# Moving the feed-forward work of three query chunks into and around the attention loop of a decoder layer

## The chip, the cores and the metric

One core of one Trainium2 chip. The time is device microseconds of one execution of the program. The kernel before was run three times for it, and once more under the profiler. TensorE (PE in the rows, its weight loads PEld), VectorE (DVE), ScalarE (ACT), GpSimd (POOL) and SyncE (SP) each work through their own instructions in order.

## The reference, cut to what matters

A decoder layer on 2048 tokens of 256 channels, in three blocks, each followed by a layer norm: an RWKV-style mixing, a cross attention over 1601 context rows, and this feed-forward layer, the part that is moved:

```python
h = bit_linear(x, w1)                    # 256 -> 1024 channels, per-token rounding, ternary w1
h = depthwise_conv1d(h.transpose(0, 2, 1), conv_w, conv_b)   # 3 taps along the tokens
h = silu(h.transpose(0, 2, 1))
y = bit_linear(h, w2)                    # 1024 -> 256, rounded with the token's largest |h|
x = _layernorm(x + y)
```

The convolution reads one token on either side, so the last column of a chunk of tokens needs the first of the next chunk. The second rounding needs, for each token, the largest absolute value over all 1024 hidden channels.

## The kernel before, in words

The program is written engine by engine, with semaphores between them. The mixing block comes first and isn't touched. Then the cross attention goes over 4 query chunks of 512 tokens (j, `NCH`), each in 13 tiles of 128 context rows (k, `KT`), so 52 steps n = 13 j + k (`NX`). One step is: TensorE makes the scores of tile n (`scores`, 5 matmuls of 512 columns into bank 6 or 7), ScalarE takes the exponential (L590) and a 16-bit copy (L594), GpSimd makes the low part (L427), and TensorE multiplies the weights of tile n - 2 with the values (`weigh`, 12 matmuls of 257 columns into banks 0 to 3). Scores n need the exponential of n - 2.

Beside this loop other products go through banks 4 and 5 in turn. `bank_uses` writes their order out by hand: a table from the spot (n, h) to a list of uses, h = 0 between the scores and `weigh`, h = 1 behind `weigh`. In each engine `bank_step` works through the uses of a spot. In chunks 0 to 2 the uses are the next chunk's queries ("zT", "qk"), the largest scores ("peak", 16 of them, which VectorE reduces at L887) and "shift"; "xqT" transposes the rounded input of the feed-forward layer, "wmean" is the mean of its weights, "hidden" is one tile of 128 hidden channels by 512 tokens: four matmuls, a ScalarE activation with the middle tap (L525), two VectorE operations for the outer taps (L700). In the last chunk `bank_uses` has the hidden tiles of chunks 0 and 1, eight each, two per step.

The ternary weights are made in chunk 2: w1 on GpSimd (`ternary`, L414 to L418), w2 on VectorE (three passes, and the sum L1080). When a chunk is done, VectorE normalises it and rounds it in the next chunk's steps 1 to 5 (`pv_out`, `pv_moments`, `x2_out`, `quantise_scales`, `quantise_rows`), ScalarE and GpSimd split it at step 6 (`xq_high` L541, L432).

Behind the attention comes the rest of the feed-forward layer: hidden tiles of chunks 2 and 3, 1024 tokens at a time (L623), silu and absolute value of all four chunks (L614 to L634), the running maximum on VectorE (L1107, L1114), the scale of each token through TensorE (L1434, L1441) and ScalarE (L638), the scaling of 32 tiles shared by VectorE (L1134) and GpSimd (L441), the rounding on ScalarE (`round_hidden`, L644), the product with w2 (`through_w2`), then the residual, moments and last norm, chunk by chunk (L700, L706, L680), and the output DMA.

## Time and profile before

| | |
|---|---|
| three runs | 627.6, 628.39 and 629.4 us, median 628.39 us |
| the profiled execution | 631.02 us, of which the span from first to last instruction is 629.2 us |
| mean granted TensorE clock | 0.908 |
| busy in the span | PE 73%, DVE 78%, ACT 53%, POOL 47% |
| first scores of chunk 0 / last product with the values | 301.7 us / 507.2 us |

The table is read from the bottom: the attention loop takes 205.5 us, what stands behind it 122.0 us. No engine is busy all the time, so the order of the waits decides.

### The profile page before, as it was taken

What the parts mean: (1) busy time and instruction counts of PE and PEld (TensorE: products, weight loads), DVE (VectorE), ACT (ScalarE), POOL (GpSimd) and SP (SyncE); (2) the same over time, 40 slices, a digit from 0 to 9 for tenths busy, and PEclk for the clock granted to TensorE, in tenths of its full rate; (3) what the DMA queues carried; (4) which work ended last, traced back from release to release, by engine and by line L of the source; (5) the groups of instructions that cost most, each with busy time, mean ns of one, the idle gap of its engine ahead of it and who ended that gap; (6) DMA issues with size and microseconds to landing.
All of it is one profiled execution on the core that took longest, in us unless ns stands there. A gap on an engine that the chain in (4) does not pass through costs nothing.

```text
span 629.2 us, 7574 instructions
## 1 busy us (share of the span) xinstructions
...
## 2 busy tenths in 40 slices
...
GB/s 292 253 1 168 0 2 0 2 0 1 1 34 2 0 2 0 2 133 1 2 1 1 2 0 1 2 1 1 1 1 1 2 2 0 0 0 0 2 6 128
DMA packets 13290, 16.39 MB, mean 26 GB/s; under 512 B 1728, under 2 KB 11073, under 8 KB 13252
## 3 DMA queue, kind: packets, MB, share of 16 engines
...
## 4 chain that ended last, share of the span: by engine, by line
DVE 42%; PE 32%; ACT 10%; issue 8%; POOL 7%; DMA 1%; ACTq 0%; DVEq 0%; POOLq 0%
PE ps L1190 30%; DVE reg L700 11%; DVE reg L1134 3%; DVE reg L887 3%; DVE stats L706 3%; POOL reg L401 2%; DVE xres L700 2%; DVE reg L1114 2%; DVE reg L696 2%; DVE xres L697 2%; POOL reg L335 2%; DVE reg L697 2%; ACT reg L469 2%; ACT xres L680 1%; ACT reg L560 1%
## 5 line engine op out<-in xcount | busy, mean ns | idle before, releaser
L1190 PE MATMUL ps<-reg 128*128 128x512 f16 (+2 forms) x892 | 203.9, 387 | 25.9 <-ACT reg L567 8.7
L1190 PEld LDWEIGHTS ps<-reg 128*128 128x128 f16 (+2 forms) x892 | 113.8, 130 | 113.8 <-ACT reg L567 13.8
L427 POOL TENSOR_TENSOR reg<-reg 128x512 f16<-128x512 f32 x52 | 62.3, 1199 | 138.3 <-ACT reg L594 136.9
L1190 PE MATMUL ps<-vals,reg 128*128 128x257 f16 (+1 forms) x624 | 79.6, 278 | 0.3 <-POOL reg L427 0.3
L1190 PE MATMUL ps<-reg,keysT 128*128 128x512 f16 (+1 forms) x260 | 68.9, 400 | 0.8 <-ACT reg L519 0.8
L590 ACT ACTIVATE reg<-ps,reg 128x512 f32<-128x512 f32 x52 | 35.6, 685 | 62.3 <-PE ps L1190 62.2
L1190 PEld LDWEIGHTS ps<-vals,reg 128*128 128x128 f16 (+1 forms) x624 | 60.4, 99 | 18.4 <-issue 1.3
L441 POOL TENSOR_TENSOR reg<-reg 128x512 f32<-128x512 f32 x17 | 29.9, 1793 | 63.4 <-ACT reg L638 63.4
L887 DVE TENSOR_REDUCE reg<-ps 128x1 f32<-128x512 f32 x64 | 33.9, 567 | 28.9 <-PE ps L1190 28.7
L700 DVE SCALAR_TENSOR_TENSOR reg<-ps,reg 128x512 f32<-128x512 f32 x64 | 43.0, 673 | 15.4 <-issue 7.5
L700 DVE SCALAR_TENSOR_TENSOR reg<-ps,ffc,reg 128x511 f32<-128x511 f32 (+2 forms) x56 | 45.6, 823 | 9.6 <-ACT reg L525 7.2
L700 DVE SCALAR_TENSOR_TENSOR reg<-ps,cols,reg 128x512 f32<-128x512 f32 x64 | 47.4, 740 | 6.8 <-PE ps L1190 4.3
L401 POOL TENSOR_TENSOR reg<-reg 128x512 f32<-128x512 f32 x32 | 37.7, 1178 | 25.5 <-DVE reg L958 24.7
L407 POOL TENSOR_TENSOR reg<-reg 128x512 f32<-128x512 f32 x32 | 46.9, 1465 | 2.6
L370 POOL TENSOR_SCALAR reg<-reg 128x512 f32<-128x512 f32 x64 | 39.3, 614 | 13.6 <-ACT reg L549 7.7
L1190 PE MATMUL ps<-reg,w1q 128*128 128x512 f16 (+1 forms) x160 | 33.9, 351 | 14.8 <-DVE reg L700 13.2
L560 ACT ACTIVATE reg<-reg 128x512 f32<-128x512 f32 x32 | 20.1, 627 | 45.6 <-DVE reg L700 45.6
L958 DVE TENSOR_TENSOR_SCAN reg<-reg,ps 128x513 f32<-128x513 f32 x32 | 40.6, 1269 | 0.0
L961 DVE TENSOR_TENSOR_SCAN reg<-reg,ps 128x513 f32<-128x513 f32 x32 | 40.1, 1253 | 0.0
L549 ACT ACTIVATE reg<-ps,cols 128x512 f32<-128x512 f32 x32 | 21.9, 686 | 32.4 <-PE ps L1190 32.3
L1190 PEld LDWEIGHTS ps<-reg,keysT 128*128 128x128 f16 (+1 forms) x260 | 26.0, 103 | 28.8 <-issue 6.7
L1190 PE MATMUL ps<-keysT,reg 128*128 128x512 f16 (+1 forms) x128 | 29.7, 341 | 9.6 <-DVE reg L887 8.2
...
## 6 DMA issues: line engine op xcount, KB each, us to landing
...
```

Source lines behind the costliest of these rows:

```text
L370: eng.tensor_scalar(tile, tile, EXP_HI, EXP_LO, ALU.min, ALU.max).then_inc(S[sem], 1)
L401: eng.tensor_tensor(eu_b[:, s], cum_e[:, c, 0:CH], eu_b[:, s], ALU.add).then_inc(S["b_out"], 1)
L407: eng.tensor_tensor(euv_a[:, u % NG], cum_ev[:, c, 0:CH], euv_a[:, u % NG], ALU.add).then_inc(S["a_out"], 1)
L427: eng.tensor_tensor(p16[1][:, s], p32[:, s], p16[0][:, s], ALU.subtract).then_inc(S["p_lo"], 1)
L441: eng.tensor_tensor(h, h, sbc[:, j * CH:(j + 1) * CH], ALU.mult).then_inc(S["m_pool"], 1)
L560: eng.activation(er_d[:, s2], er_d[:, s2], ACT.Ln).then_inc(S["l_out"], 1)
L590: eng.activation(p32[:, s], ps[:, SCORE_BANK + n % 2], ACT.Exp, bias=ln64, scale=1 / PS).then_inc(S["p_out"], 1)
L700: return eng.scalar_tensor_tensor(out=out, in0=in0, scalar=scalar, in1=in1, op0=op0, op1=op1, **kw)
L887: eng.tensor_reduce(peak[:, t, kc:kc + 1], ps[:, bank, 0:KEY_CHUNKS[kc][1]], AX_X, ALU.max).then_inc(S[f"bank{bank}_read"], 1)
L958: eng.tensor_tensor_scan(cum_e[:, c], e_lead[:, u % 2], unread, cum_e[:, c, CH:CH + 1], ALU.add, ALU.bypass).then_inc(S["cume_out"], 1)
L961: eng.tensor_tensor_scan(cum_ev[:, c], ev_lead[:, u % 2], unread, cum_ev[:, c, CH:CH + 1], ALU.add, ALU.bypass).then_inc(S["cumev_out"], 1)
L1190: return eng.matmul(out_, lhsT, rhs, start=start, stop=stop, skip_group_check=loose)
```

## The change

Three of the four chunks' feed-forward work is spread differently. Chunk 0's runs in attention chunk 2 up to its maximum and scales, and is scaled, rounded and multiplied with w2 in attention chunk 3. Chunk 1's runs in attention chunk 3 up to its scales. Chunk 2's hidden tiles are made in the last four steps, the rest behind the attention, as is all of chunk 3. Hidden tiles 0 to 2 of a chunk come in the two last steps of the chunk before. The last column's silu is made apart, from an exponential. The weights' mean moves to chunk 0 and the ternary weights to chunk 1. Silu runs on 8 tiles at once, the absolute value on 4, the maximum is a tree of three operations (`largest`). Behind the attention all 8 banks go round. "hm" and "spread" stand for what L1434 and L1441 did; `scale_tile` is on GpSimd, but for four tiles of chunk 3.

The core of the diff (lines of the old tail that go away are left out):

```diff
+TAIL = NX + 2
...
+    def put(n, h, *uses):
+        plan.setdefault((n, h), []).extend(uses)
+    put(KT - 2, 0, ("wmean", 0, 0))
+    late = [(-2, 0), (-1, 0), (-1, 1), (0, 0), (0, 1), (1, 1), (2, 0), (2, 1)]
+    for j in range(2):
+        for c, (k, h) in enumerate(late):
+            put((j + 2) * KT + k, h, ("hidden", j, c))
+    for c, (k, h) in enumerate([(-4, 0), (-3, 1), (-2, 1), (-1, 0), (-1, 1), (0, 0), (0, 1), (0, 1)]):
+        put(NX + k, h, ("hidden", 2, c))
+    for j in range(2):
+        put((j + 2) * KT + 9, 1, ("edge", j, 0))
+        put((j + 2) * KT + 11, 1, ("hm", j, 0))
+        put((j + 2) * KT + 12, 1, ("spread", j, 0))
+    for h in range(2):
+        put((NCH - 1) * KT + 10 + h, 0, ("w2", 0, h))
+        put(TAIL, 0, ("w2", 1, h))
+        put(TAIL + 1, 0, ("xqT", NCH - 1, h))
+        put(TAIL + 10, 0, ("w2", 2, h))
+        put(TAIL + 13, 0, ("w2", 3, h))
+    put(TAIL + 1, 1, ("edge", 2, 0))
     for c in range(CT):
...
         table[spot] = []
         for use in plan[spot]:
...
+            if spot[0] >= TAIL:
+                bank = (6 + m) % 8
+                m += 1
+            else:
+                bank = FREED[n % 6] if spot[0] < 0 else 4 + n % 2
...
+                if part == 0:
+                    if i == 0:
+                        used(eng, "read", ("wmean", 0, 0))
+                    eng.tensor_scalar(wrnd[:, q], w1raw[:, q], ffs[:, 4:5], RND, ALU.mult, ALU.add).then_inc(S["w_step"], 1)
+                    eng.wait_ge(S["w_step"], 2 * i + 1)
+                    eng.tensor_scalar(wrnd[:, q], wrnd[:, q], RND, 1.0, ALU.subtract, ALU.min).then_inc(S["w_step"], 1)
+                else:
+                    eng.wait_ge(S["w_step"], 2 * i + 2)
+                    eng.tensor_scalar(w1q[:, :, :].rearrange("p k n -> p (k n)")[:, q], wrnd[:, q], -1.0, None, ALU.max).then_inc(S["w_tern"], 1)
+            def scale_tile(j, c):
+                if c in (0, VECTOR_TILES):
+                    used(eng, "read", ("spread", j, 0))
+                eng.tensor_tensor(hc[j][:, c], hc[j][:, c], sbc[:, j % 2], ALU.mult).then_inc(S["m_pool"], 1)
...
+                if n == 0:
+                    eng.memset(minus16, -RND16).then_inc(S["minus_ready"], 1)
+                if j == 1 and k < 8:
+                    ternary(k // 2, k % 2)
...
+                if j == NCH - 1 and k < CT:
+                    scale_tile(0, k)
+            for j in (1, 2):
+                for c in range(CT):
+                    scale_tile(j, c)
+            for c in range(VECTOR_TILES, CT):
+                scale_tile(3, c)
...
                     elif kind == "hidden":
...
+                        if i == 0 and j == 1:
+                            eng.wait_ge(S["w_tern"], 4)
+                        if i == 0 and j == 2:
...
+                        eng.activation(hc[j][:, i], ps[:, bank], ACT.Identity, bias=ffc[:, i, 3:4],
                                        scale=ffc[:, i, 1:2]).then_inc(S["a_mid"], 1)
+                    elif kind == "spread":
+                        if j >= 2:
+                            eng.wait_ge(S["m_pool"], CT * (j - 1))
+                        eng.activation(sbc[:, j % 2], ps[:, bank], ACT.Copy).then_inc(S[f"bank{bank}_read"], 1)
...
+            def silu(j, part=0, parts=1):
+                cs = slice(CT // parts * part, CT // parts * (part + 1))
+                eng.wait_ge(S["conv_done"], j + 1 + part)
+                eng.activation(hc[j][:, cs], hc[j][:, cs], ACT.Silu).then_inc(S["silu_done"], 1)
+            def absolute(j, part):
+                cs = slice(CT // 2 * part, CT // 2 * (part + 1))
+                eng.wait_ge(S["silu_done"], j + 1 + (part if j == NCH - 1 else 0))
+                if j:
+                    eng.wait_ge(S["tree_done"], j)
+                eng.activation(habs[:, cs], hc[j][:, cs], ACT.Abs).then_inc(S["abs_done"], 1)
+            def round_hidden(j, part):
+                cs = slice(CT // 2 * part, CT // 2 * (part + 1))
+                if j < NCH - 1:
+                    eng.wait_ge(S["m_pool"], CT * j + CT // 2 * (part + 1))
+                elif part == 0:
+                    eng.wait_ge(S["m_dve"], 1)
+                    used(eng, "filled", ("w2", 0, 1))
+                else:
+                    eng.wait_ge(S["m_pool"], CT * NCH - VECTOR_TILES)
+                if j == 2 and part == 0:
+                    eng.wait_ge(S["pv_ps"], NX)
+                eng.activation(n16[j][:, cs], hc[j][:, cs], ACT.Copy, bias=RND16).then_inc(S["n_ready"], 1)
...
+                if 2 <= j < NCH:
+                    if k == 6:
+                        silu(j - 2)
+                        eng.preload_act_table_set("natural_log_exp_and_others")
+                    if k in (7, 8):
+                        absolute(j - 2, k - 7)
+                    if k == 10:
+                        eng.wait_ge(S["col_sum"], j - 1)
+                        eng.activation(ecol[:, 2], ecol[:, 1], ACT.Exp, scale=-1.0).then_inc(S["col_exp"], 1)
+                if j == NCH - 1 and k in (5, 9):
+                    round_hidden(0, k // 9)
+                bank_step((n, 0))
+                bank_step((n, 1))
             seeds(0, TPC, "x2_var", "x2_seed", NCH - 1)
...
+            out_seeds(0)
+            round_hidden(1, 0)
+            round_hidden(1, 1)
+            silu(2)
             xq_high(NCH - 1)
...
+            absolute(2, 0)
+            bank_step((TAIL + 1, 0))
+            absolute(2, 1)
+            eng.wait_ge(S["col_sum"], 3)
+            eng.activation(ecol[:, 2], ecol[:, 1], ACT.Silu).then_inc(S["col_exp"], 1)
             for c in range(CT):
...
+                bank_step((TAIL + 2 + c, 0))
+                bank_step((TAIL + 2 + c, 1))
+                if c == 5:
+                    silu(3, 0, 2)
+                    absolute(3, 0)
+            out_rows(0)
+            silu(3, 1, 2)
+            absolute(3, 1)
             eng.preload_act_table_set("natural_log_exp_and_others")
...
+            round_hidden(2, 0)
+            round_hidden(2, 1)
+            out_seeds(1)
+            out_rows(1)
+            bank_step((TAIL + 12, 0))
+            round_hidden(3, 0)
+            round_hidden(3, 1)
+            for j in (2, 3):
+                out_seeds(j)
+                out_rows(j)
         @block.vector
...
+                        y, h = hc[j][:, i], ps[:, bank]
+                        eng.wait_ge(S["a_mid"], CT * j + i + 1)
...
+            def finish_conv(j, part=0, parts=1):
+                cs = slice(CT // parts * part, CT // parts * (part + 1))
+                used(eng, "read", ("hidden", j, cs.stop - 1))
+                if j:
+                    first = hc[j][:, cs, 0]
+                    last = eng.tensor_tensor(first, first, edge[:, j - 1, cs, 0], ALU.add)
+                if j < NCH - 1:
+                    last = eng.tensor_copy(ecol[:, 0], hc[j][:, :, CH - 1])
+                last.then_inc(S["conv_done"], 1)
+            def largest(j):
+                eng.wait_ge(S["abs_done"], 2 * (j + 1))
+                then(eng.tensor_tensor(habs[:, 0:4], habs[:, 0:4], habs[:, 4:8], ALU.max))
+                then(eng.tensor_tensor(habs[:, 0:2], habs[:, 0:2], habs[:, 2:4], ALU.max))
+                eng.tensor_tensor(hmax[:, j % 2], habs[:, 0], habs[:, 1], ALU.max).then_inc(S["tree_done"], 1)
+            def last_column(j):
+                eng.wait_ge(S["col_exp"], j + 1)
+                y = hc[j][:, :, CH - 1]
+                if j < 2:
+                    then(ts(ecol[:, 2], ecol[:, 2], 1.0, ALU.add))
+                    then(eng.reciprocal(ecol[:, 2], ecol[:, 2]))
+                    then(eng.tensor_tensor(y, ecol[:, 1], ecol[:, 2], ALU.mult))
+                else:
+                    then(eng.tensor_copy(y, ecol[:, 2]))
+                eng.wait_ge(S["tree_done"], j + 1)
+                eng.tensor_reduce(hmax[:, j % 2, CH - 1:CH], y, AX_X, ALU.max, apply_absolute_value=True).then_inc(S["hmax_done"], 1)
...
+                        used(eng, "read", ("wmean", 0, 0))
                         then(ts(w2raw, w2raw, ffs[:, 5:6], ALU.mult, RND, ALU.add))
...
+                    ts(ffc[:, :, 0:3], ffc[:, :, 0:3], ffs[:, 2:3], ALU.mult, 1 / XS, ALU.mult).then_inc(S["taps"], 1)
+                if 2 <= j < NCH:
+                    if k == 2:
+                        bank_step((n, 1))
+                        finish_conv(j - 2)
+                    if k == 9:
+                        largest(j - 2)
+                    if k == 11:
+                        last_column(j - 2)
+                if n == NX - 1:
+                    out_moments(0)
+                if not (2 <= j < NCH and k == 2):
+                    bank_step((n, 1))
+                if n == NX:
+                    finish_conv(2)
             x2_out(NCH - 1)
...
             eng.tensor_tensor(xqh[:, 1], xq32, xqh[:, 0], ALU.subtract).then_inc(S["xq_lo"], 1)
...
+            bank_step((TAIL, 0))
+            out_moments(1)
+            bank_step((TAIL + 1, 1))
+            for c in range(4):
+                bank_step((TAIL + 2 + c, 0))
+            finish_conv(3, 0, 2)
+            largest(2)
+            last_column(2)
+            for c in range(4, CT):
+                bank_step((TAIL + 2 + c, 0))
+                bank_step((TAIL + 2 + c, 1))
+            finish_conv(3, 1, 2)
+            out_scale(1)
+            for half in range(2):
+                c = CT // 2 * half
+                eng.wait_ge(S["abs_done"], 7 + half)
+                then(eng.tensor_tensor(habs[:, c:c + 2], habs[:, c:c + 2], habs[:, c + 2:c + 4], ALU.max))
+                if half == 0:
+                    used(eng, "filled", ("hm", 1, 0))
+                    then(eng.tensor_tensor(hmax[:, 1], habs[:, 0], habs[:, 1], ALU.max))
+                else:
+                    then(eng.tensor_tensor(habs[:, c], habs[:, c], habs[:, c + 1], ALU.max))
+                    eng.tensor_tensor(hmax[:, 1], hmax[:, 1], habs[:, c], ALU.max).then_inc(S["hmax_done"], 1)
+            bank_step((TAIL + 11, 0))
+            used(eng, "read", ("spread", 3, 0))
+            for c in range(VECTOR_TILES):
+                last = eng.tensor_tensor(hc[3][:, c], hc[3][:, c], sbc[:, 1], ALU.mult)
+            last.then_inc(S["m_dve"], 1)
+            bank_step((TAIL + 10, 0))
+            out_moments(2)
+            out_scale(2)
+            bank_step((TAIL + 13, 0))
+            out_moments(3)
+            out_scale(3)
...
+            bank_step((TAIL, 0))
+            eng.wait_ge(S["pv_read"], TPC * NCH)
+            for i in range(1, 14):
+                bank_step((TAIL + i, 0))
...
```

In the product with w2 of the new plan ("w2", twice per chunk) two token tiles are done per use, with 9 matmuls of 256 columns each, as in `through_w2`. "hm" is four transposes of the maximum, "spread" four matmuls of a scale column against the identity.

## Rows read from the trace of the kernel before

**Rows 1.** Stretches: us; busy PE, PEld, DVE, ACT, POOL; granted clock; DMA share, GB/s

```profile
301.70:341.90 40.20, 37.46 (x252) 22.64 (x251) 28.29 (x67) 22.76 (x39) 13.94 (x12) 0.99 0.00 1
343.60:392.30 48.70, 44.30 (x306) 27.75 (x304) 28.01 (x80) 26.84 (x42) 17.36 (x15) 0.96 0.00 1
392.30:447.00 54.70, 45.60 (x303) 27.97 (x302) 38.34 (x77) 25.24 (x38) 37.30 (x27) 0.94 0.00 1
447.00:507.20 60.20, 51.42 (x352) 31.00 (x350) 39.92 (x102) 32.29 (x47) 18.86 (x15) 0.97 0.01 1
507.20:629.20 122.00, 44.87 (x256) 29.29 (x256) 102.80 (x200) 73.21 (x79) 30.24 (x19) 0.68 0.05 18
```

**Rows 2.** Waits of PE in chunks 1 to 3, us 340 to 507

```profile
PE ps L1190 <- DVE reg L700: 8.5, 5, 2.8
PE ps L1190 <- DVE reg L887: 6.1, 3, 3.8
PE ps L1322 <- DVE reg L898: 3.3, 1, 3.3
```

**Rows 3.** Timeline of ACT in the attention: start, duration, instruction, idle before

```profile
346.05 0.69 ACT L590 ACTIVATE reg<-ps,reg 128x512 f32<-128x512 f32 x1 [1.06 <-PE ps L1190]
...
348.46 0.69 ACT L590 ACTIVATE reg<-ps,reg 128x512 f32<-128x512 f32 x1 [1.06 <-PE ps L1190]
...
486.82 0.69 ACT L590 ACTIVATE reg<-ps,reg 128x512 f32<-128x512 f32 x1 [0.24 <-PE ps L1190]
...
490.95 0.69 ACT L590 ACTIVATE reg<-ps,reg 128x512 f32<-128x512 f32 x1 [0.24 <-PE ps L1190]
```

**Rows 4.** Groups of instructions by form, us 290 to 507

```profile
L427 POOL TENSOR_TENSOR reg<-reg 128x512 f16<-128x512 f32 x52 | 62.3, 1199 | 138.3 <-ACT reg L594 136.9 <-PE ps L1190 1.2
...
L594 ACT ACTIVATE reg<-reg 128x512 f16<-128x512 f32 x52 | 32.7, 630 | 1.6
...
L700 DVE SCALAR_TENSOR_TENSOR reg<-ps,ffc,reg 128x511 f32<-128x511 f32 x32 | 23.6, 748 | 7.9 <-ACT reg L525 7.2
...
L525 ACT ACTIVATE reg<-ps,ffc 128x512 f32<-128x512 f32 x16 | 12.3, 773 | 14.0 <-PE ps L1190 13.9
...
L1080 DVE TENSOR_REDUCE w2sum<-w2q 128x256 f16<-128x2048 f16 x1 | 3.7, 3719 | 0.0
```

**Rows 5.** Timeline of PE in chunk 1

```profile
366.42 0.24 PE L1190 MATMUL ps<-keysT,reg 128*128 128x65 f16 x2 [1.96 <-DVE reg L887]
366.50 2.32 PE L1190 MATMUL ps<-vals,reg 128*128 128x257 f16 x12
...
371.44 1.49 PE L1190 MATMUL ps<-vals,reg 128*128 128x257 f16 x12
```

**Rows 6.** Groups of instructions by form, us 505 to 629.2

```profile
L441 POOL TENSOR_TENSOR reg<-reg 128x512 f32<-128x512 f32 x17 | 29.9, 1793 | 63.4 <-ACT reg L638 63.4
L1134 DVE TENSOR_TENSOR reg<-reg 128x512 f32<-128x512 f32 x15 | 22.0, 1536 | 0.0
...
L644 ACT ACTIVATE reg<-reg 128x4096 f16<-128x4096 f32 x4 | 14.5, 3617 | 14.4 <-DVE reg L1134 10.6 <-POOL reg L441 3.7
...
L1107 DVE TENSOR_TENSOR reg<-reg 128x1024 f32<-128x1024 f32 x8 | 9.7, 1218 | 2.8 <-ACT reg L618 2.7
...
L614 ACT ACT_TABLE_LOAD x1 | 1.3, 1283 | 0.0
```

**Rows 7.** The chain behind the attention in order of time: start, duration, what

```profile
518.88 1.06 ACT reg L541
...
556.06 1.13 PE ps L1434 x4
...
623.77 0.60 ACT xres L680
```

**Rows 8.** Timeline of PE, product with w2 of chunk 3: start, duration

```profile
605.72 1.75 PE L1190 MATMUL ps<-w2q,reg 128*128 128x256 f16 x8 [2.01 <-ACT reg L644]
...
611.21 0.27 PE L1190 MATMUL ps<-w2sum,reg 128*128 128x256 f16 x1
```

384 lines of the change are left out of this document (130 added, 254 removed).

## The prediction

> **What bounds the kernel now.** I read the busy time by stretch first [rows 1]. The four attention chunks take 40.2, 48.7, 54.7 and 60.2 us, though each has the same 13 steps, and the rest 122.0 us. In the attention TensorE is busy for 37.5 to 51.4 us of each chunk, the other engines far less: it sets the pace, less what it waits for. Behind the attention VectorE is busy for 102.8 of 122.0 us and TensorE for 44.9, at a mean granted clock of 0.68. So the change moves work from a stretch that VectorE and ScalarE bound into one that TensorE bounds. Work moved there costs TensorE's own part, plus every wait that a queue in order hands to TensorE.
>
> Next the waits of TensorE [rows 2]: 8.5 us for the convolution's second tap, 6.1 us for the reduction of the peaks, 3.3 us before "shift". All are VectorE being late. The ScalarE timeline gives the step: plain steps are 2.41 us apart, steps with two hidden tiles 4.13 us where nothing else is in VectorE's queue [rows 3]. A hidden tile then costs 0.86 us. In the fourth chunk 16 of them, two transposes and the edge took 60.2 where 13 plain steps take 31.3, which is 1.6 to 1.7 us a tile: half of it is waiting.
>
> Last the chain behind the attention: quantised rows reach ScalarE at 518.88, 11.7 us after the last product [rows 1, 7], the first maximum is transposed at 556.06, the last norm starts at 623.77 and the span ends 5.4 us later.
>
> **The change, part by part.** Times are of the profiled execution, whose span is 629.2 us and whose own time 631.02 us, 2.6 us above the median of the runs.
>
> Chunk 0 gains the mean of the weights: one small product and its read between two peaks, +0.5 us, an estimate. The bound below is 0, as it stands where TensorE waits anyway, the one above 1.
>
> Chunk 1 gains the ternary weights, which made chunk 2 busier by 19.9 us on GpSimd and 10.3 on VectorE, and 6.0 us longer than chunk 1 [rows 1]. I give chunk 1 the price that they had there, less 1.0 us because VectorE's rounding now overlaps GpSimd's part less: 53.7, +5.0 us. Three hidden tiles of chunk 0 also land here, in steps 11 and 12; they fill the place of the 3.3 us wait behind the weights' sum of 3.7 us [rows 2, 4]. GpSimd must make a low part of 1.2 us per step [rows 4] and 2.5 us of ternary work, 3.7 against a step of 2.41. In four plain steps it falls 5 us behind, of which the lag of two steps and the longer steps from 3 on absorb all, by my walk. If not, up to 3 us.
>
> Chunk 2 sheds that work and starts from chunk 1's 48.7, less 0.5 for the mean. What is added, walked along the queues:
> - Tiles 3 to 7 in steps 0 to 2: 4.3 us, and 1.5 us since tile 5's taps queue behind the moments of the chunk before.
> - At step 6 ScalarE gets two table loads of 1.28 and a silu of 3.6 us, as many columns as the rounding [rows 6]: a block of 6.2 us. The step itself lasts 7.1 us because the peaks wait there, so the block delays the next exponential by only 1.8. The absolute values follow, 1.9 us each, in steps 7 and 8, where ScalarE has 1.3 us of its own and a transposed copy of 1.0; that copy of step 8 then holds a bank: 1.4 us of waiting.
> - At step 9 the maximum tree keeps VectorE for 4.3 us (2048, 1024 and 512 columns at 1.22 us per 1024 [rows 6]); TensorE reaches the held bank a step later: 1.5 us.
> - The edge product 0.9; chunk 1's tile 0, 0.9; the chain last column, maximum, transposes: a wait of 2.0 and 1.1 of work [rows 7]; two tiles 1.7; spread 1.1 and 0.5 of waiting.
> Sum 48.2 + 16.9 = 65.1. The wait of 2.0 us may cost clock: behind a wait of 1.96 us the twelve products of one step took 2.32 us instead of 1.49, and the granted clock of such stretches falls [rows 1, 5]; 0.9 us for it, half of what that place lost. 66.0 us, +11.3.
>
> Chunk 3 is walked afresh, without peaks. TensorE's own work: 12 scores and 15 products with the values 32.9 (2.41 shared out by columns, 5 x 512 to 12 x 257, is 1.09 and 1.32), 13 tiles 11.2, w2 for chunk 0 in four token tiles 4.0 (nine matmuls of 256 columns each, where a hidden tile's four of 512 take 0.86), edge, maximum and spread 3.1, transposes 0.9: 52.1. Its waits: 1.6 in steps 0 to 2. At step 5 a rounding of 1.9 and at step 6 the split and the block of 6.2 stand in ScalarE, with plain steps of 2.41 beside them instead of a long one: 2.9 for the low part of the rounded rows, 1.4 for the exponential of step 7, and 6.4 for the second transposed copy, which stands behind both absolute values; the hidden tile of step 9 needs it. Then 1.3 and 1.2 for banks and the maximum, 0.9 at the spread, 2.6 where chunk 0's moments stand before tiles 4 to 7. Together 18.3, and 0.9 for the clock: 71.3, +11.1. VectorE (some 45 us) and GpSimd (16 low parts and scalings, under 30 us) are covered.
>
> The attention so grows by 0.5 + 5.0 + 11.3 + 11.1 = 27.9 us.
>
> Behind the attention, times from its last product. Two convolutions and one norm more stand before the rounding: rows ready at 14.4, not 11.7. ScalarE is at chunk 1's rounding, a table load and the silu of chunk 2 until 15.2, so the split comes at 16.3, the transposes and copies end at 20.5. Edge and the first tile of chunk 3 at the low clock: 23.4. Four tiles of taps at 1.5 us (two of 0.75 [rows 4]) until 30.1, tree and last column 35.3, transposes 36.4. The tile c = 5 stands behind them in TensorE, and ScalarE's silu behind that tile: 38.1. Silu, absolute value, two tiles, a copy, chunk 0's norm, silu and absolute value again (1.9 per 2048 columns), a table load: 52.1. Rounding of chunk 2 waits for GpSimd's 8 scalings: 56.2. Chunk 1's seeds and scale, which VectorE waits for, 57.6. Chunk 3's tree 62.3, its maximum, scales and spread 66.4. Four scalings on GpSimd at 1.7 beside VectorE's (1.79 and 1.54 in rows 6): 73.2. Rounding 76.0, product with w2 5.8 [rows 8]: 81.8. Residual, moments, seeds and scale 4.3, an estimate from twelve operations of some 0.4 us: 86.1. Norm and output 5.4 [rows 7]: 91.5 us. That is 30.5 us less than 122.0. I bound it by 85 (silu not held by the tile) and 100 (taps and trees slowed by GpSimd as in rows 6).
>
> Sum: 27.9 - 30.5 = -2.6 us, a span of 626.6; in its own time 628.4. Scaled to the median, 628.39 x 626.6 / 629.2 = 625.8. A measurement of this kernel tells 0.3%, 1.9 us, from no change.
>
> The table loads are where a rule speaks against the change. The four new ones cost 1.28 us each in the sum, and in the row no gap stands behind such a load [rows 6]. The Trainium skill (ScalarE: Activation LUTs, What ACT_TABLE_LOAD costs) puts a drain of about 1.38 us beside each switch; by it the sum would be 5.5 us more.
>
> **The rivals.**
> - Forecast: both sides nearly cancel, 616 to 633. Chance 0.42.
> - The waits inside the attention overlap. Chunk 2 had 9.1 us without TensorE busy [rows 1], and the hidden tiles fill it: +16 instead of +27.9. For it: tiles at 0.86 us in undisturbed steps [rows 3]. Against: the fourth chunk paid 1.6. 613.5. Chance 0.24.
> - Slower: ScalarE's block at steps 6 to 8 starves TensorE in chunks 2 and 3, and TensorE falls to the lower of its two levels, 1.2 GHz, for the steps that follow. Three steps of 2.41 at half clock cost 7 us more per chunk, 14 together: 639. It decides if the wait of 6.4 us in chunk 3 and the one of 2.0 us in chunk 2 are followed by slow work as the 1.96 us wait was [rows 5], and if ScalarE isn't the bound there anyway, as my walk has it. The Trainium skill (TensorE: Matmul & The Clock Gate, The HAM clock gate) says that an idle array falls back to half clock. Chance 0.18.
> - Each of the four new table loads holds ScalarE for as long again behind it: 1.3 us by the row [rows 6], four times, 5.1 us if all of it reaches TensorE: 631. No gap in the trace speaks for it. The Trainium skill's drain (ScalarE: Activation LUTs, What ACT_TABLE_LOAD costs) is this case. Chance 0.06.
> - The tail is the long bound, 100 us: 634. Here GpSimd's sixteen scalings or the order tile, maximum, tile hold ScalarE. Chance 0.10.
> Range 608 to 642: it reaches from the second case with 5 us of its bounds to the third with 3. Of the forecast's 0.42, 0.26 lies more than 0.3% below before, 0.10 within 0.3% and 0.06 above. Faster: 0.26 + 0.24 = 0.50; within 0.3%: 0.10; slower: 0.06 + 0.18 + 0.06 + 0.10 = 0.40.
>
> **What would show it.** The last product with the values near 535 us, the end some 91 us later; stretches of about 41, 54, 66 and 71 us. Exponentials of steps 6 and 7 of chunk 3 over 8 us apart, with ScalarE's table loads between them. A wait of TensorE for the transposed copy before chunk 2's first hidden tile. Behind the attention VectorE waits for the seeds of chunk 1. Wrong would be attention chunks 2 and 3 under 60 us each, or a granted clock under 0.9 there, or an end more than 100 us behind the last product.

## The result, and the profile after

The changed kernel takes 639.42 us (median of 4 runs, 638.22 to 640.17) where the one before took 628.0 on the same chip: ratio 1.018, interval [1.015, 1.020], 11 us slower. Predicted were 625.8 us. Measured again in a later set it came to 1.015 [1.010, 1.020]. The profiled execution has a span of 638.4 us. Set by set the kernel before measured 628.0 to 631.8 us, so below I compare ratios within a set and stretches of the traces.

A stretch runs from the first exponential of a chunk to that of the next; the last one runs from the last product with the values to the end. View: windows of the changed kernel; columns as in [rows 1].

```profile
302.20:344.10 41.90, 39.56 (x265) 23.93 (x264) 29.94 (x72) 24.12 (x41) 14.35 (x14) 0.99 0.00 1
344.10:400.40 56.30, 47.38 (x316) 28.80 (x314) 41.73 (x80) 29.22 (x46) 36.27 (x27) 0.94 0.00 1
400.40:468.60 68.20, 54.22 (x378) 32.41 (x377) 47.32 (x105) 41.71 (x54) 18.61 (x14) 0.97 0.00 1
468.60:545.50 76.90, 60.17 (x388) 37.60 (x388) 45.49 (x89) 44.04 (x53) 36.02 (x29) 0.87 0.00 1
545.50:638.40 92.90, 34.27 (x213) 22.40 (x212) 58.07 (x145) 48.33 (x55) 17.98 (x14) 0.68 0.07 23
```

| stretch | before | predicted | after | off by |
|---|---|---|---|---|
| chunk 0 | 41.9 | 42.4 | 41.9 | -0.5 |
| chunk 1 | 48.7 | 53.7 | 56.2 | +2.5 |
| chunk 2 | 54.7 | 66.0 | 68.2 | +2.2 |
| chunk 3 | 60.1 | 71.3 | 77.0 | +5.7 |
| behind | 122.0 | 91.5 | 92.8 | +1.3 |

(41.9 is the distance of the exponentials; the window of 40.2 in [rows 1] leaves 1.7 us out.) The tail gave back what it should, 29.2 us for 30.5. The attention grew by 37.9 us, not by 27.9. So the 10 us beyond the forecast went into three chunks of attention, more than half of them into the last. Which waits it was, from the view of TensorE's waits, us 300 to 545 (engine, line, what it waited for: us in total, times, longest):

```profile
PE ps L1277 <- DVE reg L950: 12.5, 6, 4.5
PE ps L1277 <- DVE reg L763: 8.2, 7, 2.2
PE ps L1277 <- ACT reg L565: 8.1, 3, 5.5
PE ps L1417 <- POOL reg L477: 5.4, 1, 5.4
```

The taps (L763, L700 before) cost what they did in [rows 2]. The maxima of the scores (L950) cost 12.5 us, with one wait of 4.5, where the kernel before has 7.8 us over the same chunks (L887). New are 8.1 us for ScalarE's copies of the transposed rows (L565), and one wait of 5.4 for GpSimd's low part of the rounded rows (L477).

Finer still: the distances between exponentials, worked out from ScalarE's timeline of both kernels, step by step.

```
step     0-1 1-2 2-3 3-4 4-5 5-6 6-7  7-8 8-9 9-10 10-11 11-12 12-0
chunk 1
 before  2.4 2.4 3.2 3.1 5.6 3.7  7.1 3.3 3.3 4.7  4.5   3.6   1.7
 after   2.4 2.4 3.7 3.0 5.6 3.7 10.4 4.7 3.7 3.3  3.3   5.7   4.2
chunk 2
 before  2.4 2.4 3.3 3.0 5.6 3.7  9.0 3.3 3.3 4.7  3.8   6.8   3.4
 after   4.6 3.3 6.3 4.6 5.5 3.7  9.0 4.0 4.0 4.1  5.8   7.1   6.3
chunk 3
 before  2.4 2.4 4.5 5.8 5.9 5.8  8.3 4.6 4.1 6.1  2.9   3.2
 after   4.3 3.3 7.8 2.6 2.4 3.1 12.3 4.0 3.9 7.0  5.7   5.7
```

Two numbers stand out: 10.4 for 7.1 in chunk 1 and 12.3 in chunk 3, both between the exponentials of steps 6 and 7. Chunk 2's growth lies where hidden tiles stand (steps 0 to 4 and 12) and at steps 10 and 11.

In chunk 3 ScalarE's timeline shows the place (start, duration, instruction, idle before):

```profile
491.93 0.67 ACT L685 ACTIVATE reg<-ps,reg 128x512 f32<-128x512 f32 x1
...
496.92 1.06 ACT L595 ACTIVATE reg<-reg 128x1024 f16<-128x1024 f32 x1 [3.67 <-DVE reg L759]
498.00 1.28 ACT L641 ACT_TABLE_LOAD   x1
499.29 3.62 ACT L641 ACTIVATE reg<-reg 128x4096 f32<-128x4096 f32 x1
502.93 1.28 ACT L703 ACT_TABLE_LOAD   x1
504.22 0.69 ACT L685 ACTIVATE reg<-ps,reg 128x512 f32<-128x512 f32 x1
```

The exponential of step 6 is at 491.93. ScalarE then waits 3.67 us for VectorE's rounded rows, splits them, loads a table, makes the silu, loads a table: the next exponential is at 504.22. TensorE meanwhile (its timeline):

```profile
500.32 1.01 PE L1417 MATMUL ps<-ident,reg 128*128 128x128 f16 x8 [5.36 <-POOL reg L477]
501.13 2.34 PE L1277 MATMUL ps<-reg,keysT 128*128 128x512 f16 x5
503.27 2.12 PE L1277 MATMUL ps<-vals,reg 128*128 128x257 f16 x12
...
512.38 1.86 PE L1277 MATMUL ps<-reg,w1q 128*128 128x512 f16 x4 [5.46 <-ACT reg L565]
514.03 2.79 PE L1277 MATMUL ps<-vals,reg 128*128 128x257 f16 x12
```

It stands 5.36 and 5.46 us, and behind both waits it is at half clock: scores 2.34 us instead of 1.24, products with the values 2.79 instead of 1.49. A third wait, of 2.21 us for the taps at 538.51, has half clock behind it too: the products at 540.05 take 2.49 us.

In chunk 1 it is VectorE that is late. VectorE's timeline, and then GpSimd's in the same microseconds:

```profile
363.17 2.42 DVE L760 TENSOR_SCALAR reg<-xres,qsc 128x256 f32<-128x256 f32 x4
...
366.35 2.91 DVE L759 TENSOR_SCALAR reg<-reg,qsc 128x256 f32<-128x256 f32 x4
...
370.51 3.12 DVE L760 TENSOR_SCALAR reg<-reg 128x2048 f32<-128x2048 f32 x1
```

```profile
367.70 0.72 POOL L451 TENSOR_SCALAR reg<-reg,ffs 128x512 f32<-128x512 f32 x1
368.50 1.93 POOL L453 TENSOR_SCALAR reg<-reg 128x512 f32<-128x512 f32 x1
370.43 2.12 POOL L477 TENSOR_TENSOR reg<-reg 128x1024 f16<-128x1024 f32 x1
```

The four products of 256 columns with the scale, at 366.35, take 2.91 us; the kernel before took 1.14 for them. The pass over w2 at 370.51 takes 3.12 us, where the first pass of the same size took 1.28 at 343.38. TensorE's wait of 4.5 us, which ends at 369.9, is for the maxima behind the rounding.

### The profile page after: what moved, and what is told of

Its sections match the earlier page's. It is cut to its first block, busy times and chain, and to the rows that moved or that the text cites. A ratio compares the mean times of both kernels' runs of the same rounds, so it can differ in the third digit from the quotient of the medians.

```text
span 638.4 us, 7765 instructions
## 1 busy us (share of the span) xinstructions
PE 471.5 (74%) x2659; PEld 281.7 (44%) x2659; DVE 474.1 (74%) x909; ACT 338.7 (53%) x481; POOL 299.4 (47%) x280
## 4 chain that ended last, share of the span: by engine, by line
DVE 36%; PE 30%; ACT 14%; issue 12%; POOL 6%; DMA 1%; ACTq 0%; DVEq 0%; POOLq 0%
PE ps L1277 29%; DVE reg L763 12%; DVE reg L950 2%; DVE xres L760 2%; POOL reg L437 2%; POOL reg L371 2%; DVE reg L759 2%; DVE stats L769 2%; DVE xres L763 2%; ACT reg L513 2%; DVE reg L760 1%; ACT reg L641 1%; ACT reg L575 1%; ACT reg L614 1%; ACT reg L621 1%
## 5 line engine op out<-in xcount | busy, mean ns | idle before, releaser
L470 POOL TENSOR_TENSOR reg<-reg 128x512 f16<-128x512 f32 x52 | 63.8, 1228 | 153.2 <-ACT reg L689 151.0
L1277 PE MATMUL ps<-vals,reg 128*128 128x257 f16 (+1 forms) x624 | 82.0, 283 | 0.0
L763 DVE SCALAR_TENSOR_TENSOR reg<-ps,ffc,reg 128x511 f32<-128x511 f32 x64 | 47.2, 748 | 44.5 <-ACT reg L575 43.3
L1277 PEld LDWEIGHTS ps<-vals,reg 128*128 128x128 f16 (+1 forms) x624 | 62.2, 101 | 20.6 <-issue 3.1
L462 POOL TENSOR_TENSOR reg<-reg 128x512 f32<-128x512 f32 x28 | 36.7, 1337 | 59.3 <-ACT reg L580 59.3
L950 DVE TENSOR_REDUCE reg<-ps 128x1 f32<-128x512 f32 x64 | 34.0, 567 | 27.9 <-PE ps L1277 27.6
L763 DVE SCALAR_TENSOR_TENSOR reg<-ps,reg 128x512 f32<-128x512 f32 x64 | 43.1, 675 | 14.9 <-issue 7.5
L763 DVE SCALAR_TENSOR_TENSOR reg<-ps,cols,reg 128x512 f32<-128x512 f32 x64 | 47.5, 742 | 6.9 <-PE ps L1277 4.4
L1277 PE MATMUL ps<-reg,w1q 128*128 128x512 f16 (+1 forms) x224 | 40.0, 315 | 16.9 <-DVE reg L763 7.4
L1277 PE MATMUL ps<-w2q,reg 128*128 128x256 f16 x128 | 23.0, 343 | 36.4 <-issue 36.4
L437 POOL TENSOR_TENSOR reg<-reg 128x512 f32<-128x512 f32 x32 | 37.8, 1180 | 25.4 <-DVE reg L1036 24.7
L443 POOL TENSOR_TENSOR reg<-reg 128x512 f32<-128x512 f32 x32 | 46.9, 1465 | 2.6
L575 ACT ACTIVATE reg<-ps,ffc 128x512 f32<-128x512 f32 x32 | 24.8, 774 | 34.4 <-PE ps L1277 33.0
L1039 DVE TENSOR_TENSOR_SCAN reg<-reg,ps 128x513 f32<-128x513 f32 x32 | 40.2, 1255 | 0.0
```

Of the source, the lines that this page charges most:

```text
L437: eng.tensor_tensor(eu_b[:, s], cum_e[:, c, 0:CH], eu_b[:, s], ALU.add).then_inc(S["b_out"], 1)
L443: eng.tensor_tensor(euv_a[:, u % NG], cum_ev[:, c, 0:CH], euv_a[:, u % NG], ALU.add).then_inc(S["a_out"], 1)
L462: eng.tensor_tensor(hc[j][:, c], hc[j][:, c], sbc[:, j % 2], ALU.mult).then_inc(S["m_pool"], 1)
L470: eng.tensor_tensor(p16[1][:, s], p32[:, s], p16[0][:, s], ALU.subtract).then_inc(S["p_lo"], 1)
L575: eng.activation(hc[j][:, i], ps[:, bank], ACT.Identity, bias=ffc[:, i, 3:4], scale=ffc[:, i, 1:2]).then_inc(S["a_mid"], 1)
L763: return eng.scalar_tensor_tensor(out=out, in0=in0, scalar=scalar, in1=in1, op0=op0, op1=op1, **kw)
```

## The experiments

Sixteen kernels, in the order in which they build on each other; all but the first differ from the changed kernel by what is said. Chunk stretches and waits are those of each run's own profile, and a difference in brackets is to the first profile of the changed kernel.

**The changed kernel again.**

> The changed kernel itself, run beside the next three so that they have it on the same chip. Both theories: ratio to the kernel before 1.015 to 1.020; stretches from the first exponential of chunk 0 on 41.9, 56.2, 68.2, 77.0, 92.8 us.

Ratio 1.015 [1.010, 1.020]; 41.9, 55.9, 68.2, 77.1, 92.6 us, span 636.2. Its first exponential is at 300.4, that of the first profile at 302.2: the untouched front of the kernel varies by 1.8 us, so spans alone are good to 2 us. The stretches agree to 0.3 us here, but other profiles show more. Chunk 0 took 42.7 to 42.9 us in four runs below that don't touch it (no table loads, ternary apart, filler, tail order), and the run that changes only the tail has 55.3 us in chunk 1 and 69.3 in chunk 2. So one stretch of one profile is good to about 1 us.

**Without ScalarE's block.**

```diff
-                        silu(j - 2)
-                        eng.preload_act_table_set("natural_log_exp_and_others")
+                        eng.wait_ge(S["conv_done"], j - 1)
+                        eng.activation(hc[j - 2][:, 0, 0:1], hc[j - 2][:, 0, 0:1], ACT.Copy).then_inc(S["silu_done"], 1)
```

> Leaves out the silu of chunks 0 and 1 (a one-column copy in its place) and the four table loads around it, 6.2 us of ScalarE per chunk. My theory: in attention chunk 3 this block is what holds the second transposed copy (a TensorE wait of 5.5 us) and part of the low clock after it, and in chunk 2 it costs two waits of 1.3 us; 9 to 13 us less than the changed kernel, 626 to 630 us. Rival, the added TensorE work and the taps set the pace and the block lies beside them: at most 3 us less, 636 or more.

Ratio 1.001 [0.999, 1.003]. Chunk 2 took 67.0 us (-1.2), chunk 3 71.4 (-5.6), the rest as it was. The step from exponential 6 to 7 went from 12.3 to 5.9 us in chunk 3 and from 9.0 to 5.5 in chunk 2, where step 10 to 11 then took 2.0 more. The block is 6.2 us of ScalarE in both chunks. In chunk 2, where VectorE's maxima stretch the steps, a fifth of it is on the path. In chunk 3 it is 4.4 us up to the exponential of step 12; the other 1.2 lie behind that, where the wait of 2.21 us for the taps is the same as in the changed kernel but full clock follows it. Together the two chunks gave 6.8 us, less than the 9 to 13 expected and more than the rival's 3.

**The block without table loads.**

```diff
+                        eng.activation(hc[j - 2], hc[j - 2], ACT.Copy).then_inc(S["silu_done"], 1)
```

(for the same two lines)

> Left out: the silu of chunks 0 and 1 is a copy of the same size, and with it the four table loads inside the attention go; nothing else changes. Theory (a table load costs its own 1.28 us and no more): ScalarE's block in the middle of chunks 2 and 3 is shorter by 2.6 us each; chunk 2 shrinks by 0.5 us (its block costs 1.2 in all), chunk 3 by 2.0 to 2.6 of 77.0. Rival (the engine drains behind each load, by about as long as the load again): chunk 3 shrinks by 4 to 5.5 us, nearly all of the 5.6 that the block costs there, and a gap shows between the load and the next instruction in the trace of the changed kernel.

Ratio 1.008 [1.005, 1.010]. Chunk 2 67.4 (-0.8), chunk 3 74.0 (-3.1 beside the 77.1 of the same set). That is above the 2.0 to 2.6 of the theory and below the rival's 4; two loads are 2.56 us by themselves. No gap shows behind a load: 498.00 + 1.28 is 499.28, and the silu starts at 499.29. The copy takes as long as the silu, 3.60 us for 3.62. The extra 0.5 us I can't place, but up to the exponential of step 12 the chunk is 2.7 us shorter than in the first profile of the changed kernel and 3.0 shorter than in the second, so it may be no more than the difference between two profiles.

**Without the scaling on GpSimd.**

```diff
-                    scale_tile(0, k)
+                    eng.tensor_tensor(hc[0][:, k, 0:1], hc[0][:, k, 0:1], sbc[:, 0, 0:1], ALU.mult).then_inc(S["m_pool"], 1)
```

> Leaves out GpSimd's scaling of chunk 0's eight tiles in attention chunk 3 (one column each in its place). My theory: it slowed the normalisation and rounding of chunk 2 on VectorE (one group of four took 4.05 us for 1.4), so the rows reach ScalarE 3 to 4 us late and TensorE waits 5.4 us for their low part; 3 to 5 us less, 634.5 to 636.5 us, the wait for the low part near 2 us. Rival, that wait is made by ScalarE and the later wait for the second copy takes up whatever is gained: within 1.5 us.

Ratio 1.007 [1.004, 1.010]. Chunk 3 73.6 (-3.4), nothing else moved. ScalarE's timeline in that run:

```profile
491.64 0.67 ACT L687 ACTIVATE reg<-ps,reg 128x512 f32<-128x512 f32 x1
...
493.28 1.06 ACT L597 ACTIVATE reg<-reg 128x1024 f16<-128x1024 f32 x1 [0.31 <-DVE reg L761]
494.36 1.28 ACT L643 ACT_TABLE_LOAD   x1
```

The split of the rows comes 1.64 us behind the exponential of step 6 instead of 4.99. VectorE's timeline, its four normalisations of 256 columns, first in the changed kernel, where GpSimd scales beside them, then here, where GpSimd makes only its low parts of the exponentials:

```profile
485.14 4.05 DVE L760 TENSOR_SCALAR xres<-xres,mv,lnw 128x256 f32<-128x256 f32 x4
```

```profile
484.93 2.22 DVE L762 TENSOR_SCALAR xres<-xres,mv,lnw 128x256 f32<-128x256 f32 x4
```

**Without both.**

> Left out: the silu of chunks 0 and 1 with its four table loads (a one-column copy stands for it) and chunk 0's scaling in chunk 3 (one column for each tile), both at once. Alone they shortened chunk 3 by 5.6 and 3.4 us of 77.0. Theory (two waits one behind the other, each with its own price): together 8 to 9 us, chunk 3 at 68 to 69. Rival (both delays end in the same wait, that for the rounded rows' transposes and the copies behind): together no more than 6 to 6.5 us, chunk 3 at 70.5 to 71.

Chunk 3 68.2 (-8.8), chunk 2 67.0, ratio 0.997 [0.995, 1.000]. 5.6 and 3.4 add up to 9.0, and up to the exponential of step 12, where the clock behind the last wait plays no part, it is 8.5 for 4.4 and 3.4: two delays one behind the other, not one wait seen twice. The step from exponential 6 to 7 went from 12.3 to 2.7 us.

**The clock behind the waits.**

```diff
+                        if j == 2 and i == 0:
+                            for _ in range(18):
+                                mm(ps[:, bank], keysT[:, 0, 0:P], keysT[:, 0, 0:CH], True, True)
                         eng.wait_ge(S["xq_lo"], j + 1)
```

and 20 of them before the first hidden tile of chunk 2.

> Adds 18 matrix products of 128x128 by 512 on TensorE ahead of its wait for chunk 2's rounded rows, and 20 ahead of the first hidden tile of chunk 2, each about 0.22 us, written to a bank that the next real product overwrites. Theory (the waits' price includes the half clock behind them): the scores and weighings behind the two waits take 1.1 and 0.9 us a step less, chunk 3 shrinks by 1.5 to 3 us. Rival (the clock is no part of the price; ScalarE's and VectorE's queues set the step): chunk 3 stays within 0.7 us, since what TensorE gains in clock it waits away for the next exponential. If the fillers last longer than the waits they add up to 2 us.

Ratio 1.015 [1.011, 1.020]. Chunk 3 78.1 us (+1.0), the tail 91.2 (-1.6); up to the exponential of step 12 the chunk is as long as before, 61.8 us for 61.9, so the two differences only shift the border between them. The first filler left 3.0 us of waiting, and the scores behind it took 2.34 us as before. The second worked:

```profile
507.76 4.49 PE L1277 MATMUL ps<-keysT 128*128 128x512 f16 x20 [1.96 <-ACT reg L565]
512.09 1.03 PE L1277 MATMUL ps<-reg,w1q 128*128 128x512 f16 x4
512.95 1.49 PE L1277 MATMUL ps<-vals,reg 128*128 128x257 f16 x12
```

Behind it tile and products are at full clock, and the step from exponential 9 to 10 took 4.8 us instead of 7.0. The next one took 7.8 instead of 5.7. What the clock gave was waited away a step later: TensorE waits 1.64 us instead of 0.29 for the edge, which VectorE makes behind the tree. There the half clock isn't what costs. Nor is it at the first wait: ScalarE's timeline of the changed kernel has no idle time from the split at 496.92 to the end of the hidden tile's activation at 515.94, so until then ScalarE sets the pace.

**Without the tree.** `largest` of chunks 0 and 1 is one copy of 512 columns.

> Left out: for chunks 0 and 1 the tree of largest absolute values over the hidden tiles (three VectorE passes, 4.2 us together) is one copy of 512 columns, 0.7 us or less. Theory (the transposes of the largest values wait 2.1 us for the tree in chunk 2, and the half clock behind the wait costs about as much again): chunk 2 shrinks by 2 to 4 us of 68.2, chunk 3 by 0 to 1. Rival (VectorE's maxima of the next queries set chunk 2's pace anyway): chunk 2 shrinks by under 1 us.

Ratio 1.003 [1.000, 1.005]. Chunk 2 64.8 (-3.4), as the theory had it; chunk 3 74.0 (-3.0), where it had 0 to 1. TensorE's timeline around the maximum in chunk 2, first the changed kernel, then this one:

```profile
459.56 0.63 PE L1432 MATMUL ps<-ident,reg 128*128 128x128 f32 x4 [2.08 <-DVE reg L1143]
460.03 2.17 PE L1277 MATMUL ps<-reg,keysT 128*65 128x512 f16 x5
461.99 1.82 PE L1277 MATMUL ps<-reg,w1q 128*128 128x512 f16 x4
```

```profile
457.37 0.63 PE L1435 MATMUL ps<-ident,reg 128*128 128x128 f32 x4 [2.08 <-DVE reg L1146]
457.84 1.24 PE L1280 MATMUL ps<-reg,keysT 128*65 128x512 f16 x5
458.92 1.03 PE L1280 MATMUL ps<-reg,w1q 128*128 128x512 f16 x4
```

The wait is the same 2.08 us, and here no half clock follows. In the changed kernel a wait of 2.25 us for the maxima that queue behind the tree stands 8 us ahead of it (at 451.57), in this one that is gone. So the tree costs that earlier wait, 2.25 us. Behind the two waits stands half clock, another 1.7 us of TensorE. That this share belongs to the tree isn't certain. In fifteen profiles with the tree and both waits half clock follows the first, the second or both; in the last kernel below, which has the tree and both waits too (1.78 and 2.08 us), it follows neither. Of chunk 3's 3.0 us, 1.2 lie behind the exponential of step 12, where the wait of 2.21 us is followed by full clock as in the run without the block.

**The ternary weights apart from the rounding.**

```diff
-                if j == 1 and k < 8:
-                    ternary(k // 2, k % 2)
+                if j == 1:
+                    for i, at_ in enumerate((0, 1, 2, 7, 8, 9, 9, 10)):
+                        if k == at_:
+                            ternary(i // 2, i % 2)
```

> GpSimd's ternary work in chunk 1 is kept off steps 3 to 6, where VectorE normalises and rounds chunk 0; nothing else changes. My theory: it slowed those VectorE operations (four of 256 columns 2.5 us for 1.4, 2.9 for 1.1) and so lengthened TensorE's wait at the peaks to 4.5 us; 2.5 to 4 us less than the changed kernel, 635.5 to 637 us, with that wait back near 2 us. Rival, the wait is VectorE's own ternary pass for w2 and the order of its queue: within 1 us of the changed kernel.

Ratio 1.011 [1.008, 1.014]; chunk 1 54.7 (-1.5), chunk 0, which isn't touched, 42.7 (+0.8): the two together are only 0.7 us shorter, within the rival's 1. The step 6 to 7 fell from 10.4 to 5.5 us, more than expected, so the mechanism was the theory's. But step 11 to 12 rose from 5.7 to 9.2, where the first hidden tile waits 3.9 us for the last part. Moved earlier instead, beside VectorE's maxima (the mean at step 8 of chunk 0, the parts at n = 9 to 14, 20, 21):

> The mean of the weights is made at step 8 of chunk 0 instead of step 11, and GpSimd's eight ternary parts stand at steps 9 to 12 of chunk 0 and 0, 1, 7, 8 of chunk 1: beside VectorE's maxima, which read PSUM and took 0.69 us with or without GpSimd at work, and no longer beside VectorE's rounding of chunk 0's rows. Theory (GpSimd's passes over SBUF slow VectorE's passes over SBUF, and that is the larger part of chunk 1's 7.5 us): chunk 0 stays within 0.5 us of 41.9, chunk 1 shrinks by 3 to 5 us of 56.2, and the multiplications of VectorE there take about their 2.22, 2.04 and 1.14 us again. Rival (GpSimd's own low parts are late, wherever the ternary stands): chunk 0 grows by 2 us or more, and the two together shrink by under 1.5.

Ratio 1.009 [1.006, 1.013]; chunk 1 52.6 (-3.6), chunk 0 44.3 (+2.4), the two together 1.2 less: by these numbers the rival's case. But this profile is the slowest of its eight runs (638.75 us, median 636.14), and in two kernels below with the same chunks 0 and 1 they took 43.4 and 50.9 us, 3.8 less together. VectorE's timeline where 2.42, 2.91 and 3.12 us stood:

```profile
364.16 2.03 DVE L761 TENSOR_SCALAR reg<-xres,qsc 128x256 f32<-128x256 f32 x4
...
366.95 1.14 DVE L760 TENSOR_SCALAR reg<-reg,qsc 128x256 f32<-128x256 f32 x4
...
369.34 3.13 DVE L761 TENSOR_SCALAR reg<-reg 128x2048 f32<-128x2048 f32 x1
```

The roundings are at their old price, which is what the theory said of VectorE. The w2 pass isn't: it now stands beside GpSimd's own low part (L477).

**Where the transposes of the rounded rows stand.** One step later in chunks 1 to 3.

> TensorE's two transposes of the rounded rows stand one step later (behind the weighing of step 8 and ahead of that of step 9) in chunks 1 to 3. Theory (TensorE stands at them in its own queue although exponentials are ready, 5.4 us in chunk 3): it does one step more first, and the waits shrink by a step's 2.4 to 2.7 us, of which ScalarE's block behind takes part: chunk 3 shrinks by 1 to 2.5 us, chunks 1 and 2 by 0 to 1. Rival (ScalarE's block stands behind the same rows and ends last anyway): every stretch stays within 0.5 us and the wait goes to the exponential of step 7.

Chunk 1 55.9, chunk 2 66.8 (-1.4), chunk 3 78.3 (+1.3); ratio 1.014 [1.010, 1.018]. A miss in chunk 3: the wait for GpSimd halved to 2.7, and that for the copies, which the hidden tile of step 9 needs, rose from 5.5 to 7.3.

**ScalarE's block two steps earlier**, `k == 4` for `k == 6`.

> ScalarE's block of chunks 2 and 3 (load, silu, load) goes two steps earlier, from step 6 behind the exponentials to step 4, so that it runs while VectorE makes the scales and rounds the rows, and the rows' high part at step 6 no longer stands in one queue section with it. Theory (the block and the wait for the rounded rows stand one behind the other in chunk 3): they overlap, chunk 3 shrinks by 2.5 to 4.5 us of 77.0 and chunk 2 by about 0.5. Rival (ScalarE's work is what bounds that part, wherever it stands): chunk 3 changes by under 1 us and the wait for the low part of the exponentials at step 4 takes the place of the one at step 6.

Ratio 1.015 [1.009, 1.020], so nothing, but for two reasons that cancel: chunk 3 73.8 (-3.2), chunk 2 71.7 (+3.5), where the theory had a gain of 0.5. In chunk 2 the copies of the next chunk's queries stand at steps 3 and 4, the block delays them, and TensorE waits 5.1 us for them. Chunk 3 has no next chunk.

**The order in the tail.** Chunk 3's largest values and scales ahead of w2 of chunk 2, and VectorE's tree ahead of chunk 1's scale.

> Behind the attention the maximum and the scales of chunk 3 go ahead of the product with w2 of chunk 2, and VectorE makes chunk 3's trees before it waits for the seeds of chunk 1. My theory: VectorE idles 9.3 us for those seeds while the last chunk's maximum waits for nothing else, so 7 to 10 us less, 629.5 to 632.5 us. Rival, GpSimd's scalings of chunk 2 and TensorE's product with w2 bound that stretch: at most 2 us less.

Ratio 1.005 [1.002, 1.008]; tail 87.7 (-5.1), less than expected. VectorE's timeline of the tree:

```profile
593.49 1.21 DVE L1253 TENSOR_TENSOR reg<-reg 128x1024 f32<-128x1024 f32 x1
594.74 1.64 DVE L1256 TENSOR_TENSOR reg<-reg 128x512 f32<-128x512 f32 x1
597.56 2.25 DVE L1253 TENSOR_TENSOR reg<-reg 128x1024 f32<-128x1024 f32 x1 [1.18 <-ACT reg L649]
599.84 1.64 DVE L1258 TENSOR_TENSOR reg<-reg 128x512 f32<-128x512 f32 x1
601.52 1.64 DVE L1259 TENSOR_TENSOR reg<-reg 128x512 f32<-128x512 f32 x1
```

These five take 8.4 us; in the changed kernel, where GpSimd had finished its scaling, the same five took 1.22, 0.69, 1.22, 0.69 and 0.69. The order saved the wait and put the tree beside GpSimd's eight scalings, which themselves took 12.78 us instead of 9.84.

**Chunk 3's scalings on VectorE alone.**

```diff
-            for c in range(VECTOR_TILES):
+            for c in range(CT):
                 last = eng.tensor_tensor(hc[3][:, c], hc[3][:, c], sbc[:, 1], ALU.mult)
```

> Chunk 3's eight scalings stand on VectorE alone, instead of four on it and four on GpSimd. In the trace the shared four and four took 6.8 us, 1.43 us each on VectorE and 1.7 on GpSimd; a product of that size took VectorE 0.69 us where GpSimd was idle. Theory (the two engines' passes over SBUF exclude each other): all eight take VectorE 5.5 us, the first rounding starts 2.9 us earlier, the tail shrinks by 1.3 to 2 us of 92.8. Rival (GpSimd takes work off VectorE, and 1.43 us is VectorE's own price): eight take 11.4 us, and the tail grows by 4 us.

Ratio 1.008 [1.005, 1.011]; tail 89.7 (-3.1), more than the 1.3 to 2 expected. The changed kernel's four and four, and the eight here:

```profile
611.98 5.70 DVE L1264 TENSOR_TENSOR reg<-reg 128x512 f32<-128x512 f32 x4 [1.81 <-ACT reg L580]
```

```profile
612.02 6.78 POOL L462 TENSOR_TENSOR reg<-reg 128x512 f32<-128x512 f32 x4 [13.41 <-ACT reg L580]
```

```profile
610.03 4.90 DVE L1262 TENSOR_TENSOR reg<-reg 128x512 f32<-128x512 f32 x8 [1.81 <-ACT reg L578]
```

Eight on one engine take 4.90 us, four on each of two take 6.78.

**Together.** The ternary parts early, the block at step 4 in chunk 3 only, chunk 0's scalings at steps 0 to 3, 7, 7, 8, 8, the two edits in the tail.

> Together: the ternary parts early as in the first of these runs, chunk 3's scalings on VectorE alone, ScalarE's block at step 4 in chunk 3 only (at 6 in chunk 2, where the next queries' copies stand at steps 3 and 4), chunk 0's scalings at steps 0 to 3, 7, 7, 8, 8 of chunk 3, and chunk 3's largest values ahead of w2 of chunk 2 in the tail. Theory (the separate prices add up): tail 87 to 86, chunk 3 77.0 less 3.2 and less 2 to 3, chunk 1 less 3 to 5: span 638.4 less 13 to 16, or 622 to 625.5, ratio to the kernel before 0.990 to 0.995. Rival (the waits hide one another): half of it, span 630 to 632, ratio 1.00 to 1.005.

Ratio 0.988 [0.984, 0.992]; 43.4, 50.9, 68.2, 73.9, 83.4 us, span 621.7: faster than before by 1.2%, more than the 0.5 to 1.0% expected. Then with the transposes later in chunk 2:

> The combined kernel with the transposes of the rounded rows one step later in chunk 2 only, where that alone shortened the stretch by 1.4 us. Theory (they are independent): chunk 2 at 66.8, span 620 to 621, ratio to the kernel before 0.985 to 0.990. Rival: what is gained in chunk 2 is lost ahead of the largest values at step 11, within 0.5 us of the combined kernel's 621.7.

Ratio 0.986 [0.981, 0.991]; chunk 2 67.1, chunk 3 74.5, tail 83.0, span 620.8: within what can be told from the one before it. Then with chunk 2's maximum and spread behind chunk 3's eight hidden tiles, and the engines' queues in the tail fitted to it (chunk 1's seeds ahead of chunk 2's rounding, the product with w2 between its halves):

```diff
-    put(TAIL + 6, 1, ("hm", 2, 0))
-    put(TAIL + 8, 1, ("spread", 2, 0))
+    put(TAIL + 10, 0, ("hm", 2, 0))
+    put(TAIL + 10, 1, ("spread", 2, 0))
```

> That kernel, with chunk 2's largest values' transposes and their spreading behind all of chunk 3's hidden tiles in the tail, so that TensorE doesn't stand 6.7 us at them, and GpSimd scales chunk 2's tiles 1.2 us each beside ScalarE's work instead of beside VectorE's tree (which took 8.4 us there for 5.5 alone). Theory: tail 83.4 shrinks by 4 to 7 us, span 614 to 617, ratio 0.977 to 0.983. Rival (chunk 2's late rounding and products with w2 then end last): tail within 1 us of 83.4.

Ratio 0.979 [0.977, 0.982], 618.08 us; windows of this kernel:

```profile
300.50:344.80 44.30, 40.60 (x265) 24.36 (x264) 30.70 (x71) 24.23 (x41) 21.69 (x19) 0.96 0.00 1
344.80:397.40 52.60, 46.59 (x315) 28.32 (x313) 38.14 (x79) 29.19 (x45) 28.66 (x22) 0.97 0.00 1
397.40:463.80 66.40, 53.79 (x379) 32.61 (x377) 48.17 (x105) 41.63 (x54) 18.60 (x14) 0.97 0.00 1
463.80:535.90 72.10, 57.55 (x388) 36.34 (x386) 43.17 (x89) 44.04 (x53) 36.99 (x30) 0.93 0.01 1
535.90:614.80 78.90, 32.15 (x212) 22.17 (x212) 61.74 (x149) 48.53 (x55) 12.59 (x10) 0.70 0.08 27
```

The tail is 78.9 us, 4.1 less than in the kernel before it. The other stretches are not touched by this edit and still differ from it by up to 2.4 us (chunks 0 and 1 took 2.6 more together, chunk 3 2.4 less). This version beats both kernels. It keeps the whole idea of the change and moves what stood at the wrong step.

## Why the prediction was wrong

The forecast was a small gain, 2.6 us; measured was a loss of 9.2 us in the profile. What failed is the price of the work inside the attention, 37.9 us for 27.9: most of VectorE's passes were priced as if GpSimd stood idle beside them, and the sum for chunk 2 left a term out.

**Right.** The tail, nearly step by step. Behind the last product the rows were split at 15.1 us (16.3 predicted), the taps ended at 29.7 (30.1), the second table load ended at 52.1 (52.1), the spread was copied at 66.3 (66.4), the scalings ended at 73.2 (73.2), w2 at 82.9 (81.8), norm and output at 92.8 (91.5). The one step that was off is w2: behind the long wait three of its four groups ran at half clock, 1.9 us for eight matmuls instead of 1.04, and it took 7.0 us, not 5.8. The signs named for the trace were there: exponentials 6 and 7 of chunk 3 more than 8 us apart, the wait for the transposed copy before a hidden tile, VectorE waiting 9.3 us for the seeds of chunk 1. One of the signs of being wrong was there as well: the granted clock of chunk 3 is 0.87, under 0.9. Chunk 0 was right at nothing instead of 0.5.

**Wrong, chunk 1: "less 1.0 us because VectorE's rounding now overlaps GpSimd's part less".** It overlaps more. The ternary parts stand at steps 0 to 7, the rounding at 3 to 5 and w2's pass at 6. Without the deduction the term would have been 54.7; measured 56.2. Moving the ternary parts away made chunk 1 3.6 us shorter in that run, of which chunk 0 took 2.4; in the two combined kernels with the same front both chunks together were 3.8 us shorter.

**Wrong, chunk 3: "VectorE and GpSimd are covered".** That was judged by busy time, and I left VectorE's rounding at its price alone while adding GpSimd's scalings beside it. They cost 3.4 us, and those stand in a chain, rounding, split, block, exponential, that has no slack. GpSimd itself was put at under 30 us and was busy for 36.0. The block I had in the sum as 1.4 for the exponential and 6.4 for the copy; measured it is 4.4 to 5.6. So 3.4 of the 5.7 us are explained by this step. Of the other 2.3, about 1.2 is half clock behind the third wait: from the exponential of step 12 to the last product it took 15.1 us here and 13.9 in three runs (no block, rows later, no tree) where the same wait of 2.21 us is followed by full clock. I had 0.9 for the clock in the whole chunk, and at the two waits of 5 us it costs nothing by the filler run and ScalarE's timeline. What is left, about 1 us, is not separated.

**Wrong, chunk 2: the sum and the tree.** The terms listed there add up to 18.7 us, not to the 16.9 in the sum; what is missing is 1.8, as much as the term for ScalarE's block. With it the chunk would have been 67.8 for 68.2 measured, and the forecast a gain of 0.8 us instead of 2.6. That 67.8 is so close is in part luck, as its terms were off both ways. Steps 0 to 3 took 7.7 us more than those of chunk 1 before, where I had 5.8. The block cost 1.2 for 1.8. To the tree and the clock I gave 1.5 and 0.9, and without the tree the chunk was 3.4 us shorter; chunk 3, where I gave the maximum 1.2 us, lost another 3.0, 1.2 of them by the clock at its end.

**The rivals.** Of the total, 639 us, the half-clock rival gave the number, but not by its mechanism: its three steps at half clock in each chunk would be 14 us, and little of it reached the path. In chunk 3 the slow rows behind the three waits add up to some 6 us more than at full clock, an estimate from TensorE's timeline; of these 2.1 stood beside ScalarE's busy queue, 2.2 were waited away a step later in the filler run, and 1.2 show at the end. It was right that ScalarE's block starves TensorE in chunk 3 (4.4 to 5.6 us), wrong in chunk 2 (1.2). The overlap rival (attention +16) and the long tail are out by their stretches. The table loads cost their own 1.28 us each: by the drain of the Trainium skill (ScalarE: Activation LUTs, What ACT_TABLE_LOAD costs) the two loads of chunk 3 would have been worth 5.3 us; taking them out gave 3.1 of that chunk, and no gap stands in the trace.

**What the sign hung on.** Two terms of 28 and 30 us were set against each other, and the difference, 2.6, was smaller than the error of one of them. The chance of faster, 0.5, rested on walks that, in the attention, priced every VectorE instruction as if GpSimd were idle.
